# Decays of a state-space scan moved to PSUM, with a new order of the work around the scan

## The edit

The decays of the two states of a scan lie in PSUM (`pA`, two banks) instead of SBUF, in one buffer instead of two; ScalarE makes all four pieces in the odd slot, after the scan of that slot's states. To free the banks, the row sums have one bank instead of two, and the weights lie in the bank of C's copies; waits keep TensorE's writes of C apart from the weights' use. The order in a slot changes: `turn` and `spread` ahead of `gather_sums`, all of `logits` ahead of the scan or read-out, `weights` after `keep_turned`, and both copies in even slots, ahead of `prepare` (but for C's, where a group of weights was made just before).

```diff
-        pS = [ps(f"fl_ps{b}", [P, 512])[:, 0:ROW] for b in range(2)]
+        pS = ps("fl_ps", [P, 512])[:, 0:ROW]
         pW = ps("fl_pw", [P, 512])
-        weight = pW[:, 0:GU * NJ * NH].rearrange("p (c h) -> p c h", h=NH)
+        weight = pW[:, 2 * TC:2 * TC + GU * NJ * NH].rearrange("p (c h) -> p c h", h=NH)
...
-            if not early(q, 2):
-                pe.wait_ge(s["added"], q - 1)
+            if not early(q, 1):
+                pe.wait_ge(s["added"], q)
...
         def edges_tensor(pe, S):
+            turn(pe, S + GU)
+            spread(pe, S + GU)
             if not early(S.number, 2):
                 gather_sums(pe, S - 2)
-            turn(pe, S + GU)
-            spread(pe, S + GU)
...
-            dA = sb("mb_dA", [P, 4, KD, 1 + TC])
+            taps = sb("mb_taps", [P, CONV, D])[:]
-            pB, pC = ps("fl_pb", [P, 2, TC]), ps("fl_pc", [P, 2, TC])
+            pB, pC = ps("fl_pb", [P, 2, TC]), pW[:, 0:2 * TC].rearrange("p (r t) -> p r t", r=2)
+            pA = ps("fl_pa", [P, 1024])[:, 0:2 * KD * (1 + TC)].rearrange("p (s k t) -> p s k t", s=2, k=KD)
...
                     if S:
                         add(dve, S - 3)
+                        if at % 2:
+                            dve.wait_ge(s["C"], two.number + 1)
                         scale(dve, S - 1)
                     steps = logits(dve, S) if S and S.n % GU == 0 else None
                     if steps:
-                        next(steps)
+                        for _ in steps:
+                            pass
                     if at % 2:
                         read_out(two)
                     else:
                         scan(two)
-                    if steps:
-                        next(steps)
-                        next(steps)
-                        next(steps)
-                        next(steps)
...
-                    if not early(m, 4):
-                        act.wait_ge(s["h"], two_states(p).number - 1)
+                    if not early(m, 2):
+                        act.wait_ge(s["h"], two_states(p).number)
                     for k in range(KD):
-                        ins = nc.scalar.activation(dA[:, n % 4, k, 1:], DT[:, n // NS % 2, k, :], ACT.Exp,
+                        ins = nc.scalar.activation(pA[:, n % 2, k, 1:], DT[:, n // NS % 2, k, :], ACT.Exp,
...
-                    if S and S.n % GU == 0:
-                        weights(act, S)
                     if not early(c, 1):
                         give_out(c - 1, at)
                     prepare(c + 1, 1 - b, at)
-                    decay(M + 2)
+                    if at % 2:
+                        decay(M + 1)
+                        decay(M + 2)
                     if S:
                         keep_turned(act, S + GU)
                     if S and S.n % GU == 0:
+                        weights(act, S)
+                        act.wait_ge(s["hc"] if at % 2 else s["C"], two_states(M).number + 1)
                         weights_again(act, S)
...
-                    if at % 2:
-                        copies_b(two + 1)
-                    else:
-                        copies_c(two)
                     if S:
                         edges_tensor(pe, S)
+                    last = S or pair_beside(M - 1)
+                    behind = not S and last.n % GU == 0
+                    if not at % 2:
+                        copies_b(two + 1)
+                        if not behind:
+                            pe.wait_ge(s["scaled"], last.number)
+                            copies_c(two)
                     if at % 2 and not early(M.number, 2):
                         sum_up(two - 1)
...
                     prepare(c + 1, 1 - b, at)
+                    if behind:
+                        pe.wait_ge(s["scaled"], last.number)
+                        pe.wait_ge(s["weight"], last.of(GU) + 1)
+                        copies_c(two)
```

More of the change, by code:

```diff
@@ L619, in add @@
             dve.wait_ge(s["summed"], q + 1)
-            nc.vector.tensor_tensor(at, at, pS[p.n % 2], ALU.add).then_inc(s["added"], 1)
+            nc.vector.tensor_tensor(at, at, pS, ALU.add).then_inc(s["added"], 1)
         def one_hot(act, p):
@@ L678, in gather_sums @@
             pe.wait_ge(s["turned_sb"], q + 1)
-            if not early(q, 2):
-                pe.wait_ge(s["added"], q - 1)
+            if not early(q, 1):
+                pe.wait_ge(s["added"], q)
             for j in range(NJ):
-                mm = nc.tensor.matmul(pS[n % 2], OH[:, n % (2 * GU), j, :], G[n // GU % 2][:, n % GU * NJ + j, :],
+                mm = nc.tensor.matmul(pS, OH[:, n % (2 * GU), j, :], G[n // GU % 2][:, n % GU * NJ + j, :],
                                       start=j == 0, stop=j == NJ - 1)
@@ L942, in streams @@
             DTR = sb("mb_dtr", [BX, TC])
-            dA = sb("mb_dA", [P, 4, KD, 1 + TC])
             dB, H = (sb(f"mb_{n}", [P, 2, KD, 1 + TC]) for n in ("dB", "h"))
             HC = sb("mb_hc", [P, 2, 2, KD, TC])
-            taps = dA[:].rearrange("p b k t -> p (b k t)")[:, 0:CONV * D].rearrange("p (j d) -> p j d", j=CONV)
+            taps = sb("mb_taps", [P, CONV, D])[:]
             XN = [t.rearrange("p b k t -> p (b k t)")[:, u * D:(u + 1) * D] for t in (dB[:], H[:], HC[:, 0]) for u in range(3)]
@@ L1100, in _ @@
                 nc.vector.memset(LOWER[:], float(-np.log(ROOT)))
-                nc.vector.memset(dA[:, :, :, 0:1], 0.0).then_inc(s["set"], 1)
+                nc.vector.memset(pA[:, :, :, 0:1], 0.0).then_inc(s["set"], 1)
                 def inflow(p):
@@ L1123, in scan @@
                     line = lambda t: t.rearrange("p s k t -> p (s k t)")
-                    nc.vector.tensor_tensor_scan(line(H[:]), line(dA[:, n % 2 * 2:n % 2 * 2 + 2]), line(dB[:]), ZERO[:, 0:1],
+                    nc.vector.tensor_tensor_scan(line(H[:]), line(pA), line(dB[:]), ZERO[:, 0:1],
                                                  ALU.mult, ALU.add).then_inc(s["h"], 1)
@@ L1133, in read_out @@
                         dve.wait_ge(s["y"], m - 1)
-                    nc.vector.tensor_tensor(HC[:, n % 2], H[:, :, :, 1:], pC[:].unsqueeze(2).to_broadcast([P, 2, KD, TC]), ALU.mult
+                    nc.vector.tensor_tensor(HC[:, n % 2], H[:, :, :, 1:], pC.unsqueeze(2).to_broadcast([P, 2, KD, TC]), ALU.mult
                                             ).then_inc(s["hc"], 1)
```

## What the kernel has to compute

```python
e = leaky_relu(s_src[src] + s_tgt[tgt], 0.2)
agg = segment_sum(proj[src] * exp(e - shift)[:, :, None], tgt)   # the division by the sums comes later
dA = exp(dt[:, :, None] * A)                # decays, 16 states per channel, 256 channels
dBx = (dt * xc)[:, :, None] * Bm[:, None, :]
def step(h, t):
    dA_t, dBx_t, C_t = t
    h = dA_t * h + dBx_t
    return (h, h @ C_t)
```

## Where the time went without the edit

| | before |
|---|---|
| median of 3 runs | 4058.36 us (4055.39 to 4064.12) |
| profiled execution | 4045.67 us |
| its span | 4043.9 us |
| TensorE, VectorE, ScalarE, GpSimd busy | 75%, 66%, 54%, 65% |
| 1400 to 2000 us (scan loop): the same | 80%, 80%, 65%, 71% |
| granted TensorE clock, 1400 to 2000 us | 0.92 |

### Its profile

The page is one execution under the profiler, slowest core; times in us unless marked ns, Lnnn a source line. Parts: engine busy times, 40 slices in busy tenths (PEclk is TensorE's granted clock), DMA queues, the critical chain, the costliest instruction groups (busy, mean ns, idle before and its releaser), DMA issues. The chain is left out here.

```text
span 4043.9 us, 60997 instructions
## 1 busy us (share of the span) xinstructions
PE 3026.9 (75%) x16306; PEld 2230.1 (55%) x16307; DVE 2660.9 (66%) x4225; ACT 2168.4 (54%) x4819; POOL 2625.3 (65%) x2119
## 2 busy tenths in 40 slices
PE   7455566517888777878878778888885789839998
PEld 5354445415555555556556556556564355438887
DVE  6577466626878877877887887887886588611111
ACT  2222367616666666656666766666764466512222
POOL 1688667776767767766777767777775467434443
PEclk9687777758988999889999999898888899969999
DMA  6333433454444444444344444344447233236665
GB/s 218 99 84 82 130 97 104 119 166 107 116 107 111 110 111 109 113 109 107 104 119 109 109 114 111 107 117 111 111 117 144 61 89 103 77 120 144 142 142 107
DMA packets 295783, 460.78 MB, mean 114 GB/s; under 512 B 59431, under 2 KB 217880, under 8 KB 295288
## 3 DMA queue, kind: packets, MB, share of 16 engines
q0 software_dynamic: 116320, 279.61, 28.6%
q1 hardware_dynamic: 179224, 178.73, 15.0%
HBM read 394.01 MB, written 63.43 MB: 113 GB/s over the span
## 5 line engine op out<-in xcount | busy, mean ns | idle before, releaser
L567 POOL DMA_INDIRECT el_g<-table,el_ix x1344 | 1534.1, 1141 | 609.3 <-issue 384.0
L683 PE MATMUL fl_ps<-el_g,el_oh 128*128 128x260 f32 x3520 | 1020.6, 438 | 225.2 <-DVE el_g L610 145.7
L683 PEld LDWEIGHTS fl_ps<-el_g,el_oh 128*128 128x128 f32 x3520 | 733.7, 220 | 366.7 <-DVE el_g L610 154.9
L567 POOL DMA_INDIRECT el_g<-table,eg_src x436 | 581.3, 1333 | 206.2 <-issue 124.0
L610 DVE TENSOR_TENSOR el_g<-el_g,fl_pw 128x1024 f32<-128x1024 f32 x440 | 533.6, 1213 | 29.1 <-ACT fl_pw L654 18.4
L643 ACT CAST el_oh<-fl_ptx 128x512 f32<-128x512 bf16 x444 | 255.1, 575 | 494.9 <-remote 310.8
L1124 DVE TENSOR_TENSOR_SCAN mb_h<-mb_dA,mb_zero,mb_dB 128x900 f32<-128x900 f32 x224 | 468.1, 2090 | 56.5 <-issue 31.4
L663 PE MATMUL fl_ptx<-el_ident,el_oht 128*128 128x128 bf16 x1776 | 190.5, 234 | 313.7 <-ACT el_sx L644 178.5
L1375 PE MATMUL fl_py<-mb_hc,ident 128*128 128x448 f32 x896 | 424.6, 600 | 0.0
L1251 ACT ACTIVATE mb_dA<-mb_dt,mb_a 128x224 f32<-128x224 f32 x900 | 382.7, 475 | 33.2 <-issue 17.1
L663 PEld LDWEIGHTS fl_ptx<-el_ident,el_oht 128*128 128x128 bf16 x1776 | 141.2, 105 | 428.3 <-issue 373.2
(11 more groups left out here) (306 smaller groups left out, 5361.9 us busy)
## 6 DMA issues: line engine op xcount, KB each, us to landing
el_dst<-dst_rows SPq DMA_DIRECT2D x446, 128.0 KB
ex_w<-in_moe_W SPq DMA_DIRECT2D x56, 512.0 KB
el_g<-table,el_ix POOLq DMA_INDIRECT x1344
ex_x<-routed_x SPq DMA_DIRECT2D x56, 257.0 KB
el_g<-table,eg_src POOLq DMA_INDIRECT x436
mb_x<-sorted_x SPq DMA_DIRECT2D x30, 224.0 KB
table<-px_tr SPq DMA_DIRECT2D x7, 910.0 KB, 7.8
el_g<-in_x SPq DMA_DIRECT2D x7, 896.0 KB, 8.1
```

Source lines behind the costliest of these rows:

```text
L567: pool.indirect_dma_start(out=G[b // GU][:, b % GU * NJ + j, :], out_offset=None, in_=dram["table"], in_offset=bass.IndirectOffsetOnAxis(a ...
L683: mm = nc.tensor.matmul(pS[n % 2], OH[:, n % (2 * GU), j, :], G[n // GU % 2][:, n % GU * NJ + j, :], start=j == 0, stop=j == NJ - 1)
```

## On the chip

Change in run time: +6.2%.

The changed kernel took 4307.3 us (median of 8 runs, 4301.22 to 4320.55) against 4055.54 us before: 6.23% slower, ratio 1.0623, 95% interval 1.0604 to 1.0643. Its profiled execution spans 4291.0 us, 247 us more than before. The first and the last scan tell where: the scans ran from 957.3 to 3091.4 us before and run from 969.0 to 3327.6 us now, so the loop over the chunks grew from 2134.1 to 2358.6 us. That is 224 of the 247 us, or 8.0 us for each of the 28 chunks.

A forecast was written before the change was run, and what follows sets the result against it. VectorE was taken to set the pace in the loop over 28 chunks, so the change could only move its waits. 4058 + 24 (lost decay buffer) - 12 (B's copies earlier) = 4070 us, range 3990 to 4125.

The forecast's parts named there:

- I expect no faster scan from decays in PSUM: VectorE's scan in the chunk loop: its work stays the same and its own length is no wait, so no gain counted.
- ties TensorE to VectorE's add: Row sums in the chunk loop: one bank makes TensorE depend on VectorE's add, mostly hidden inside the scan's 2.09 us.
- The lost second buffer of decays costs 24 us: Around state 8, two more activations between scans, 0.85 us, push the scan back in each chunk: 28 x 0.85 = 24 us.
- B's copies ahead of the projection win 12 us, since the wait moves to the add: Per chunk, inflow wins at most 1.09 us, less 0.64 us for turn and spread: 28 x 0.45 = 12 us.
- The weight's place beside C mostly fits inside the scan: VectorE's scaling waits for C's copies; this should mostly fit inside the scan's 2.09 us, with no cost counted.

## Looking back

### Why the prediction was wrong

The forecast was 4070 us, 12 us above the 4058.36 us then known; the kernel came out at 4307.3, 252 us above the 4055.54 of all its runs. Slower was the side that the forecast leaned to (0.48), but the loss is some twenty times the 12 us and comes in the main from a part that it put at nothing.

**The main cause** is the reading of the decays from PSUM. The parts of the change, put in one after the other, lead from the kernel before to the whole: the new order (with the weights in the bank of C's copies) took 1.0029 of before, one buffer of decays beside it 1.0154, one bank for the row sums as well 1.0300, and the decays in PSUM, which is the whole change, 1.0623. The last step, 3.2% of the time before, is half of the loss; the bank is 1.5%, the single buffer 1.2%, the order 0.3%. These ratios come from several sessions. On one chip, a scan that reads a constant from PSUM while ScalarE writes the decays to SBUF took 4267.67 us (1.0621); with the two places exchanged, the scan reading from SBUF and ScalarE writing to PSUM, it took 4150.13 us (1.0326), next to the 4139.73 us of the kernel with all its decays in SBUF. So it is the reads and not the writes, 2.8% on that chip.

Step by step:

- *"I expect no faster scan from decays in PSUM"*, and no price for the move. This step failed. The instruction is as long as before, 2088 for 2089 ns, but an equal length of the scan was taken for an equal cost. With its input in PSUM other waits grew: ahead of VectorE's scaling from 21.4 to 87.9 us (1100 to 3000 us, the two kernels with a constant), and the kernel took 3.2% longer.
- *One bank of sums "ties TensorE to VectorE's add", but this should "mostly fit inside the scan's 2.09 us".* This step failed too. With one bank alone the kernel took 4197.87 instead of 4024.65 us, and TensorE stood 327.3 us (1100 to 3000 us) before its sums for the add. The forecast looked at the room on VectorE; the wait stands in TensorE's program order, and what comes behind it in that order stands too. In the changed kernel, after one such wait of 5.75 us, the sums took 3.80 us, for 2.00 behind a busy TensorE. In the new order the bank costs 1.5%, and this wait is 126.9 us; turn and spread no longer stand behind the sums there, which is a likely reason but was not tried by itself.
- *The lost second buffer of decays costs 24 us.* Right in kind, but its size hangs on the order. In the new order, with two banks and the decays in SBUF, it cost 46 us (4082.8 us with one buffer, 4036.31 with two), nearly twice the forecast; in the old order it gained 0.4% (4008.42 for 4024.65 us). The scan's idle time grew in both, 52.6 to 76.3 and 50.0 to 69.8 us (1100 to 3000 us); in the old order the wait ahead of the inflow shrank by 51.6 us at the same time, and why was not isolated.
- *B's copies ahead of the projection win 12 us, since the wait moves to the add.* The mechanism held, the 12 us did not: with the order alone the inflow's wait fell from 113.4 us to none and the add's rose from 50.5 to 194.8 us (1100 to 3000 us), and the kernel was 0.3% slower, 4036.31 for 4024.65 us.
- *The weight's place beside C mostly fits inside the scan.* With the decays in SBUF it did: the order alone, which has the weights there, kept the kernel within 0.3%, with 34.3 us ahead of the scaling for 16.0 before (1100 to 3000 us). With the scan's reads in PSUM it did not: this is the wait of 87.9 us of the first step, 74.0 of it "remote" and all of that in the slots in which the scaling waits for C's copies. That the copies' signal was late is argued from this, not shown.

**What stays open.** Why the scan's reads from PSUM delay the others is not settled. Two things change at once with them: VectorE reads PSUM for 2.09 us on end, and GpSimd's gathers run beside the scan (0.96 for 1.16 us each). No run parted the two. The Trainium skill, page "SBUF — State Buffer", section "Who interferes with whom", says that a VectorE instruction with two SBUF inputs contends with a GpSimd instruction that reads SBUF, and one with at most one, outside the two-port modes, doesn't; the gathers' 1.16 and 0.96 us agree. The same section of the Trainium skill says that TensorE and ScalarE never wait on another engine's SBUF access; no run here tests that. No run shows either what delays the work that waits for TensorE: with a constant decay, ScalarE's "remote" wait ahead of its copy of `spread` is 126.1 us with the scan's reads in PSUM and 16.2 us without, but it is 158.1 us in the kernel before, whose scan reads SBUF.

### What to carry to other kernels

An operand's place is not priced by the length of the instruction that reads it: compare the waits of the other engines with the operand in either place, and split writer and reader by letting each use a dummy. PSUM banks are a shared budget; a second bank between a matmul group and the engine that drains it is slack in TensorE's program order, and without it TensorE stood 327.3 us of 1900 in the old order here, so price it there and not on the draining engine. Effects of parts don't add: the bank cost 4.2% in one order and 1.5% in another, the single buffer gained 0.4% in one and cost 1.2% in the other, so take a change apart by putting its parts in one after the other; and a copy moved ahead of a long projection only moved the wait to the next thing behind that projection.

### What the runs showed of the hardware that was not expected

- A scan of 900 elements takes 2.09 us with its decays in SBUF or in PSUM, yet the kernel with the reads in PSUM was 2.8% slower on the same chip (4267.67 for 4150.13 us).
- Work that waits for TensorE can begin well after the recorded end of the matmul that it waits for: ScalarE's copy of a projection, whose records are 1.69 us long and show no obstacle, began 6.56 us after them in the changed kernel. Such ends are modelled, and an idle time marked "remote" is the hint. The kernel before shows the same: after 4.18 us of waiting ("remote"), one inflow product began 2.69 us after the recorded end of the copies of B that it reads.
- GpSimd's gathers took 0.96 us each with the scan's decays in PSUM and 1.16 us with them in SBUF, and the kernel with the faster gathers was the slower one.
- Row sums took 2.00 us at a granted clock of 1.00 and 3.80 us at 0.50, the latter after 5.75 us of waiting. The Trainium skill, page "TensorE: Matmul & The Clock Gate", section "Part 1: The HAM clock gate", puts the lower clock, 1.2 GHz, down to an idle array; the trace agrees in this pair.
